# Value matmuls three slots behind the causal minimum, group transposes one slot later, in a fused two-layer attention and expert kernel

## The edit

Each value matmul group of a key tile is listed one slot later: key tiles 0 to 2 in slots 7, 11 and 15 of their group in place of 6, 10 and 14, and tile 3 in slot 2 of the next group in place of 1. ScalarE's copy of the finished group (listed with the value matmuls of tile 3) moves with it. The transposes of the finished group move from slot 6 to slot 7 of the next group. The causal minimum stays where it was. No instruction is added or taken away.

```diff
             if step >= 1 and i == 0:
                 slot.append(("causal", step - 1, tps - 1))
-            if 0 <= step < groups and i % 4 == 2 and i > 4:
+            if 0 <= step < groups and i % 4 == 3 and i > 4:
                 slot.append(("value", step, i // 4 - 1))
             if step >= 1:
-                if i == 1:
+                if i == 2:
                     slot.append(("value", step - 1, tps - 1))
-                if i == 6:
+                if i == 7:
                     slot.append(("out", step - 1))
             if i == 4 and 0 <= step + 1 < groups:
                 slot.append(("send", step + 1))
```

## The computation

```python
def _L0_attn_ref(x, Wq, Wk, Wv, Wo):        # 16 heads of 16, 4 key/value heads
    q = (x @ Wq).reshape(B, S, N_KV, GROUP, HEAD_DIM)
    k = (x @ Wk).reshape(B, S, N_KV, HEAD_DIM)
    v = (x @ Wv).reshape(B, S, N_KV, HEAD_DIM)
    scores = jnp.einsum('bqkgd,bskd->bkgqs', q, k) * scale
    causal = jnp.triu(jnp.ones((S, S), dtype=bool), k=1)
    scores = jnp.where(causal, jnp.finfo(scores.dtype).min, scores)
    attn = jax.nn.softmax(scores, axis=-1)
    out = jnp.einsum('bkgqs,bskd->bqkgd', attn, v)
    return out.reshape(B, S, N_EMBD) @ Wo

def _L0_ffn_ref(x, W_up, W_gate, W_down, gate_inp):   # 16 experts of width 448, 4 per token
    ...
    h = jax.nn.silu(g) * u
    y = jnp.einsum('neh,ech,ne->nc', h, W_down, dense_w)

xn = _layernorm(x)
x = x + _L0_attn_ref(xn, ...) + _L0_ffn_ref(xn, ...)
xn = _layernorm(x)
x = x + _L1_attn_ref(xn, ...) + _L1_ffn_ref(xn, ...)   # linear attention; 8 experts, 2 per token, and a shared one
return x
```

## Baseline

| | |
|---|---|
| median of 3 runs | 547.21 us (545.53 to 549.23) |
| profiled execution's own time | 549.06 us |
| its span | 547.3 us |
| TensorE matmuls busy | 474.2 us (87%) |
| VectorE busy | 295.4 us (54%) |
| ScalarE busy | 185.1 us (34%) |
| GpSimd busy | 154.3 us (28%) |

### One profiled run, no edit

How to read it: one execution, slowest core, us unless ns; L and a number is a source line. 1 busy time by engine, 2 the same in 40 slices (tenths; PEclk the granted TensorE clock), 3 DMA queues, 4 the chain that set the end, 5 groups by cost and what they waited for, 6 DMA issues and landing times.

```text
span 547.3 us, 7884 instructions
## 1 busy us (share of the span) xinstructions
PE 474.2 (87%) x2275; PEld 314.2 (57%) x2275; DVE 295.4 (54%) x892; ACT 185.1 (34%) x425; POOL 154.3 (28%) x165
## 2 busy tenths in 40 slices
PE   0693699999999999999999999999866999789960
PEld 0351366666666666666666666666445445768840
DVE  9688145444445455545545455433399555725535
ACT  4541122223334334334333343343530461114420
POOL 9102133232232223232323222121100002764550
PEclk9997699999999999999999999999857899899985
DMA  6469935244441444143143111100535400441226
GB/s 208 150 172 177 224 123 197 66 142 143 139 140 45 137 140 140 35 146 123 49 140 131 45 37 40 30 22 20 198 131 179 158 0 20 105 97 58 86 80 230
DMA packets 24630, 61.61 MB, mean 113 GB/s; under 512 B 5216, under 2 KB 11744, under 8 KB 24544
## 3 DMA queue, kind: packets, MB, share of 16 engines
q1 hardware_dynamic: 17392, 42.50, 25.2%
q0 software_dynamic: 6720, 18.36, 11.2%
q10 hardware_dynamic: 480, 0.26, 0.2%
HBM read 43.93 MB, written 12.45 MB: 103 GB/s over the span
## 4 chain that ended last, share of the span: by engine, by line
PE 78%; DVE 15%; issue 3%; DMA 2%; ACT 1%; POOL 0%; DVEq 0%; POOLq 0%; SPq 0%; ACTq 0%
PE ps L1272 26%; PE ps L1292 15%; DVE acc L931 4%; PE ps L1283 4%; PE ps L1345 4%; PE ps L1155 4%; PE ps L1312 4%; PE ps L1333 3%; PE ps L1398 3%; PE ps L1259 2%; PE ps L1169 2%; PE ps L1444 1%; PE ps L1102 1%; PE ps L1390 1%; DVE rstd L773 1%
## 5 line engine op out<-in xcount | busy, mean ns | idle before, releaser
L1272 PE MATMUL ps<-m0wug,xgT 128*128 x376 | 160.7, 550 | 0.7 <-ACT xgT L593 0.7
L980 DVE CUSTOM_DVE_ANT_0 xT<-ps,mask_qk 128x128 f32<-128x128 f32 (+3 forms) x128 | 62.3, 486 | 87.4 <-PE ps L1312 87.3
L563 POOL DMA_INDIRECT m0y<-vf,m0dest x47 | 49.4, 1051 | 183.3 <-DVE vf L973 183.3
L697 ACT ACTIVATE pT<-ps 128x512 f32<-128x512 f32 (+3 forms) x128 | 56.0, 442 | 122.2 <-PE ps L1333 122.1
L1292 PE MATMUL ps<-m0wd,hT 112*128 x376 | 90.1, 382 | 0.0
L1272 PEld LDWEIGHTS ps<-m0wug,xgT 128*128 128x128 f32 x376 | 66.4, 193 | 40.3 <-issue 39.6
L1292 PEld LDWEIGHTS ps<-m0wd,hT 112*128 112x128 f32 x376 | 68.9, 190 | 13.5 <-issue 5.1
L549 POOL DMA_INDIRECT xg<-m0x,m0ids x47 | 45.7, 972 | 92.9 <-PE ps L1259 59.0
L675 ACT COPY hT<-ps 112x512 f32<-112x512 f32 x47 | 27.5, 586 | 51.6 <-PE ps L1283 51.0
L549 POOL DMA_INDIRECT later<-m1x,m1ids x23 | 21.9, 951 | 80.6 <-DVE m1ids L899 73.9
L973 DVE COPY vf<-ps 128x256 f32<-128x256 f32 x47 | 20.0, 425 | 44.3 <-PE ps L1292 44.3
(11 more groups left out here) (246 smaller groups left out, 657.1 us busy)
## 6 DMA issues: line engine op xcount, KB each, us to landing
m0wug<-in_wug SPq DMA_DIRECT2D x16, 896.0 KB, 4.9
m0wd<-in_wd SPq DMA_DIRECT2D x16, 448.0 KB, 6.1
m0wug<-m0y SPq DMA_DIRECT2D x8, 512.0 KB, 3.8
qa<-q_parts SPq DMA_DIRECT2D x24, 128.0 KB, 2.3
m0wug<-in_wug SPq DMA_DIRECT2D x1, 2048.0 KB, 9.6
pT<-m1y SPq DMA_DIRECT2D x8, 256.0 KB, 4.5
acc<-in_x SPq DMA_DIRECT2D x2, 512.0 KB, 4.2
m0x<-xn SPq DMA_DIRECT2D x1, 1024.0 KB, 5.6
```

Of the source, the lines that this page charges most:

```text
L563: pool.indirect_dma_start(out=m.y_dram, out_offset=bass.IndirectOffsetOnAxis(ap=m.dest[:, n:n + 1], axis=0), in_=ysb[:, n % YBUF, :], in_o ...
L697: nc.scalar.activation(pT[:, kb % 2, j, kb * P:S], ps[:, 1 + n % 2, kb * P:S], ACT.Exp).then_inc(p_sb, 1)
L980: nc.vector.tensor_tensor_reduce(xT[:, 0, 0:L], ps[:, 0, 0:L], mask_qk[:, S - L:S], 1.0, NEG, ALU.add, ALU.max, rowmax[:, g, i:i + 1]).the ...
L1272: last = mm_(ps[:, bank, 0:m.H], xgT[:, t % 2, c, :], m.wug[:, bass.ds(slot, 1), c, part, :].rearrange("p a n -> p (a n)"), start=c == 0, ...
```

## Measured

New time over old: 1.0056, so slower.

The changed kernel takes 550.5 us (median of 16 runs, 549.28 to 551.76) against 547.42 us (545.53 to 549.46): a ratio of 1.0056, 95% interval 1.0042 to 1.007, so about 3.1 us slower. The forecast was 547.9 us in a range up to 550.4.

A forecast was written before the change was run, and what follows sets the result against it. TensorE was taken to bound the stretch interleaving attention and the first expert layer; with only reshuffling there and 0.7 us more from the drain, 547.2 + 0.7 = 547.9 us, range 545.2 to 550.4.

The forecast's parts named there:

- the waits for the causal minimum that the change can remove: Drain after 378 us, no expert work between slots: TensorE's waits for the causal minimum there were the only direct gain.
- nothing but reshuffling: Long stretch, 130 to 378 us: matmuls wait only for the row maximum, 1.8 us; change within half a microsecond.
- about +0.7 us in the drain: Drain: net of earlier probability matmuls and a later last reciprocal, added to 547.2 us to give 547.9 us.
- The 5.0 us that the prediction named: TensorE over the whole kernel: idleness ahead of the value line that waits for the causal minimum end, 5.0 us.
- the 0.8 us that the prediction credited for it: Drain: last probability matmul no longer behind value tile 2 (1.08 us); about 0.8 us comes through, given VectorE's first combination.
- one more combination stands ahead of the last reciprocal: Drain, VectorE: a third combination before the final group's transposes adds 2.1 us; net, the reciprocal comes 1.3 us later.
- 0.75 us of this: Drain's end: output projection ends at 419.4 in place of 418.07; about 0.75 us of the delay reaches the end.
- The prediction's rival: Transposes behind the widest score tile: eight 0.5 us waits, 4 us, plus 2.1 us, 553.3 us; slower by over 1% 0.08.

## Afterwards

### Why the prediction was wrong

The prediction said: no instruction is added; the waits for the causal minimum that the change can remove lie in the drain behind the expert tiles; in the long interleaved stretch nothing but reshuffling within half a microsecond; about +0.7 us in the drain; 547.9 us. The kernel took 550.5 against 547.4 us.

- **The step that failed is "nothing but reshuffling" in the long stretch.** It asked only which waits stand ahead of the moved matmuls. It didn't ask which wait the moved matmuls filled. The transpose of the row maxima waits for VectorE to read the score tile ahead of it, 0.80 us from score tile to transpose, and the value matmuls of tile 3 (0.43 us) were the only work between the two. They were free there. One slot later the 0.80 us are still paid, now empty, and the value matmuls cost 0.56 us in a place where TensorE had nothing to wait for. Five groups have all three pieces: 2.8 us, where the trace shows 2.85 between the 13th and 45th expert tile and the medians differ by 3.1. TensorE's waits ahead of the maxima's transpose rose from 1.8 to 3.6 us in all, by less than the loss, because before the change the rest of the gap was filled. (In two of the five groups the distance is 1.04 us.) The wait that remained before (six times, at most 0.5 us) was in the rows that the prediction rested on; it was read as a small price and not as the rest of a gap that something was filling.
- **That this is the cause is shown, not argued.** With value tile 3 alone put back, the kernel took 547.26 us against 547.18 (ratio 0.9999). In the kernel before, swapping only the order of the maxima's transpose and value tile 3 inside their slot cost 3.0 us (550.14 against 547.18), of which its trace shows 2.25 in the long stretch. In the changed kernel, moving the transpose behind the value matmuls again, all value matmuls still one slot later, gave 546.96 us.
- **TensorE kept the order of its list.** The expert matmuls listed behind the waiting transpose start only with it (245.32 and then 245.44 us), though they need nothing of it and ScalarE's copy into their input `xgT` had ended by 245.07. This agrees with the Trainium skill, page "PSUM — Partial Sum Buffer", section "Engine vs sequencer instructions", which says that matmuls start and complete in program order. On such an engine a moved instruction changes the price of what stood around it.
- **Right: the waits that the change removes are small and lie in the drain.** Idle time of the value matmuls that the causal minimum ended fell from 1.9 us, in four places after 378 us, to none. (The 5.0 us that the prediction named count the weight loads' idle time too, which overlaps the matmuls.) It bought nothing: in the drain VectorE's own work set the pace. From the last causal minimum to the last addition of the output projection VectorE never stood idle, and that took 20.25 us in both kernels. The last causal minimum started at 398.40 us before and 401.28 after, no earlier than the 2.84 us delay brought along; the 0.8 us that the prediction credited for it did not come in this trace.
- **Right in kind: one more combination stands ahead of the last reciprocal.** Three combinations take 6.34 us where two took 4.19, and the reciprocal comes at 408.14 in place of 403.12, 2.2 us later beside the 2.8 brought along. The prediction let 0.75 us of this through to the end; in these traces 0.04 came through (last addition of the output projection 2.88 us later, the 45th and 46th of the 47 expert tiles 2.84), since the third combination is one that VectorE would have made behind the reciprocal anyway. The term is not cleanly measured, since the clock differed: the output projection took 7.17 us in the changed kernel and 9.64 before. The run with value tile 3 put back has the other pieces in the drain one slot later, and no loss: 547.26 against 547.18 us, with an interval of about 1 us to either side. There the additions did wait for the output projection, 1.4 us in all, as the prediction expected of the change.
- **The prediction's rival was priced in the right currency and at the wrong place.** It said that transposes behind the widest score tile might wait 0.5 us each. With the transposes moved alone they wait 0.79 to 0.97 us, and the kernel loses 7.5 us. In the change as made they don't wait, since value tile 0 (1.07 us of matmuls) moves with them and stays between.

### What to carry to other kernels

On an engine that is busy nearly all the time and works in program order, look at what a moved instruction stood in front of before you price the move: if the next instruction waits for another engine's answer to the one ahead, the moved work was free, and elsewhere it costs its full time. The signature is a short leftover wait (here 0.17 us, in two groups 0.41) right behind the piece; the full gap is the distance from the producer to the waiting instruction (0.80 us, in two groups 1.04), and it doesn't shrink when the filler leaves. When such lists are shifted, shift filler and waiter together; and don't widen a distance to another engine's result that no row shows as waited for.

### What the runs showed of the hardware

The granted clock in the drain differs from trace to trace and makes single traces of it hard to compare. Stretches of 4 us on TensorE from 392 us on (busy us, instructions, granted clock, DMA share, GB/s), kernel before:

```profile
392.00:396.00 4.00, 3.15 (x18) 0.88 0.90 338
396.00:400.00 4.00, 2.48 (x19) 0.55 0.46 163
```

the changed kernel:

```profile
392.00:396.00 4.00, 4.00 (x15) 0.51 0.83 295
396.00:400.00 4.00, 3.68 (x16) 0.50 0.90 355
```

and the kernel with value tile 3 put back:

```profile
392.00:396.00 4.00, 3.00 (x23) 1.00 1.01 404
396.00:400.00 4.00, 1.05 (x12) 0.95 0.61 196
```

and the changed kernel with the maxima's transpose moved to the later slot as well:

```profile
392.00:396.00 4.00, 3.04 (x20) 1.00 0.94 370
396.00:400.00 4.00, 2.21 (x21) 0.83 0.69 250
```

Full grant is 2.4 GHz and the level near 0.50 is 1.2 GHz. The clock was at full grant through the long stretch in all traces (1.00 from 127 to 378 us) and fell once the expert work had ended, at a different moment each time. The value matmuls of tile 0 took 1.93 us in the drain of the kernel before and 1.07 us in its long stretch. From the 45th expert tile's copy to the last addition of the output projection it was 43.4 us before and in the changed kernel, 42.7 with tile 3 put back, 42.0 with the two neighbours swapped, 43.8 with the group transposes moved alone and 41.2 with the maxima's transpose moved later. The lists differ too, so how much of these 2.6 us is the clock's is not shown. That is why the main reading rests on marks inside the long stretch and on medians.
